# Squares and scaling of four normalizations on ACT, and a gather that keeps pace with the next batch

## The chip, the cores and the metric

The kernel runs on one core of one Trainium2 chip. The metric is the device time of one execution in microseconds. The engines are PE (TensorE, matmuls), DVE (VectorE), ACT (ScalarE), POOL (GpSimd) and SP (the engine that issues most DMAs); each has its own queue of instructions and meets the others at semaphores alone.

## What is computed

Sixteen graphs of 1024 nodes with 64 features pass through four residual layers. Ahead of each stands a normalization with ReLU:

```
h = maximum((x - mean(x)) / sqrt(var(x) + 1e-5), 0)      # over the 64 features of a node
x = x + layer0(h)   # D^-1/2 (A + I) D^-1/2 (h W0), ReLU
x = x + layer1(h)   # concat(h, G h, G^2 h, G^3 h) W^T + b, G = scaled (A + I)
x = x + layer2(h)   # thinned neighbour lists, weighted quantiles of the neighbours' rows, then an MLP
x = x + layer3(h)   # A (h W3) + b
```

The normalizations are called norm0 to norm3. A node has some 4 neighbours besides itself; layer 2 sorts the rows of up to 8 (for a few wide nodes up to 16).

## The kernel before

A batch is one graph. Its x lies as 128 partitions by 8 tiles of 64 features (128x512). The work of five batches is in flight: a *turn* does for batch b (current) layer 0, layer 1, the row lists and the start of layer 2; for c = b - 2 the sort, the quantiles, the MLP and layer 3; for n = b + 1 the load and cast of the adjacency; d = b - 3 gets its last sum and its store. Batch b - 1, between, is what POOL gathers: 72 indirect DMAs (L403), each of 128 rows of 64 features, fetch the neighbours' rows (`slots`) that the sort (L1008 and what follows) reads in the next turn. Turns run from the first load to the last store, so that for most of the kernel every engine does the same sequence once per turn.

The order on each engine is written out by hand in the four loops over `turns`; nothing reorders it. An engine waits on a semaphore, and all that is queued behind waits with it. Buffers that engines hand to each other in turn are numbered by tables at the top of the kernel (TR for the two banks `ps_tr`, KEY for the two halves of `ps_key`, PROD for `ps_prod`, NORM for the normalizations); `prod_full`, `tr_full` and `key_full` count what PE has finished there.

On DVE each operation of a chain waits for the one before it (`step`). A normalization is `norm_stats` (sum L976, centre L977, square L978, sum of squares L979), then a square root of 8 columns on ACT (`deviation`, L465), then `norm_apply` (reciprocal L984, for two of them a factor L986, and ReLU times scale L987). Between the two halves DVE has other work: for norm1 a part of the sort, for the others one list of row keys.

The places that the steps below go by, in the order of a turn:

- the sort (L1008 and on), then `layer0_out` (L1217), which reads lin0 from PE, then norm1, whose result PE transposes (h1), multiplies (lin1) and uses as own weights of v1 (L585);
- `split` (L992, L993) cuts an fp32 result into a bf16 top, a middle and a low part, which PE multiplies with the adjacency (L596, L604) for v1, v2, v3 (layer 1), h0 (layer 0) and h3 (layer 3);
- the row lists: PE makes the keys of 128 nodes in one half of `ps_key` (`row_keys`, L681 to L685), DVE takes the eight largest (`row_list`, L1181); eight such lists per turn;
- the MLP on PE (L772, L775), read by DVE at `add_mlp` (L1248), then norm3, h3 and lin3; norm2 gives `h2`, which SP stores as the table that POOL gathers from; norm0 prepares layer 0 of the next batch;
- `row_numbers` (L1185) releases the gather; `weights` prepares the quantiles;
- `place` (PE L627, DVE L1127) opens the next turn: PE then transposes the adjacency (L568), with ACT copying, and does h0 and lin0, which ends with L615 and is followed by the compaction (L645).

Of the kernel before, what the change touches and what calls it, by code (L numbers as in the profile page):

```python
# [48 lines left out]
def gnn_stack(nc, x_in, adj, nodemask, w_l0, w_l1, b_l1, w1, b1, w2, b2, w_l3, b_l3, out):  # L49
# [38 lines left out]
    FEAT = numbered(turns, [("b", "h1"), ("c", "agg")])  # L88
    NORM = numbered(turns, [("b", "norm1"), ("c", "norm3"), ("b", "norm2"), ("n", "norm0")])

    ctx = ExitStack()
    with ctx:
# [88 lines left out]
        stat = sb("stat", [P, 5, T], f32)  # L181
        deg, s_sum, s_var, s_std, s_rstd = [stat[:, i, :] for i in range(5)]
# [160 lines left out]
        def _(pool):  # L343
# [93 lines left out]
        def _(act):  # L437
# [926 lines left out]
```

## Time and profile before

| | |
|---|---|
| median of 3 runs | 2121.08 us (2119.11 to 2126.35) |
| the profiled execution | 2125.95 us, its span 2124.2 us |
| busy share of the span | DVE 77%, PE 67%, POOL 63%, ACT 22% |
| mean granted TensorE clock | 0.775 |

The span runs from the first to the last instruction of the profiled execution, whose own time has 1.75 us around it. A busy share is an average over stages: DVE is busy for 77% and yet waits for PE at several places of every turn, and PE for DVE. So the rows below follow one turn in order of time, and of each idle stretch show what ended it. "DVEq L1113" as a releaser is the signal that DVE's queue sent at that line.

### The profile page before, as it was taken

The numbers are of one execution on the slowest core, as the hardware profiler recorded it, in microseconds if no ns is written. First come the engines' busy times: TensorE is split into PE (matmuls) and PEld (weight loads), VectorE is DVE, ScalarE is ACT, GpSimd is POOL, SyncE is SP. The second block draws the span as 40 slices with busy tenths as digits, with TensorE's granted clock in tenths as the row PEclk, the third lists the DMA queues.
The fourth block names the chain that finished last, engine by engine and source line by source line (L and its number), as shares of the span: only waits on it lengthen the run. The fifth ranks groups of instructions, "written<-read, shape, count | busy, mean of one in ns | idle before, by whom it ended". The sixth has DMA issues, their size and how long they took to land.

```text
span 2124.2 us, 24253 instructions
## 1 busy us (share of the span) xinstructions
PE 1426.6 (67%) x8885; PEld 818.9 (39%) x8997; DVE 1626.7 (77%) x2443; ACT 460.7 (22%) x756; POOL 1346.1 (63%) x1196
## 2 busy tenths in 40 slices
PE   1867587776768687675858767686876767683304
PEld 1444344343444344343434434344443434441202
DVE  1365888878797987879798887979888797988554
ACT  3321312222131222213122221313222220210000
POOL 2037876758677675857757585875757587676720
PEclk9989688687778878777887877787887777786555
DMA  3123423333232323333232333323233332112220
GB/s 114 60 61 67 81 55 61 73 43 90 21 101 35 71 64 51 81 44 90 24 70 64 51 82 43 91 24 70 64 52 80 44 91 24 26 24 27 26 15 5
DMA packets 106610, 120.13 MB, mean 57 GB/s; under 512 B 71486, under 2 KB 71614, under 8 KB 106430
## 3 DMA queue, kind: packets, MB, share of 16 engines
q0 software_dynamic: 36864, 37.82, 17.4%
q1 hardware_dynamic: 69566, 79.98, 11.9%
q8 instruction: 103, 1.69, 0.3%
q14 instruction: 77, 0.63, 0.1%
HBM read 109.27 MB, written 8.45 MB: 55 GB/s over the span
## 4 chain that ended last, share of the span: by engine, by line
DVE 52%; PE 28%; issue 9%; POOL 8%; DMA 1%; ACT 1%; DVEq 1%; POOLq 0%; SPq 0%; ACTq 0%
PE ps_tr L596 9%; POOL slots L403 7%; DVE lists L1181 5%; DVE slots L1001 5%; PE ps_tr L604 4%; DVE slots L1000 4%; DVE slots L1083 3%; PE ps_misc L775 3%; PE ps_misc L704 2%; PE ps_tr L585 2%; DVE slots L1008 2%; DVE slots L1009 2%; PE ps_prod L615 2%; DVE slots L1034 2%; DVE low L993 2%
## 5 line engine op out<-in xcount | busy, mean ns | idle before, releaser
L403 POOL DMA_INDIRECT slots<-h_rows,row_no x1152 | 1334.3, 1158 | 688.6 <-issue 346.5
L596 PE MATMUL ps_tr<-adj_t,y_mid 128*128 128x512 bf16 x960 | 270.0, 427 | 72.6 <-DVEq L994 65.0
L448 ACT ACTIVATE columns_t<-ps_tr 128x512 f32<-128x512 f32 (+1 forms) x192 | 112.8, 595 | 737.7 <-PE ps_tr L604 547.8
L1181 DVE MAX8 lists<-ps_key 128x8 f16<-128x1024 f32 x128 | 157.7, 1232 | 100.5 <-PE ps_key L685 90.7
L596 PEld LDWEIGHTS ps_tr<-adj_t,y_mid 128*128 128x128 bf16 x1024 | 100.5, 107 | 284.4 <-issue 217.7
L472 ACT ACTIVATE adj_n<-adj_f 128x1024 f16<-128x1024 f32 x128 | 134.4, 1050 | 157.5 <-PE ps_key L649 79.3
L596 PE MATMUL ps_tr<-adj_t,z_mid 128*128 128x512 bf16 x254 | 86.7, 503 | 90.5 <-DVEq L994 90.5
L604 PE MATMUL ps_tr<-adj_t,low 128*64 128x512 bf16 x1024 | 141.3, 400 | 0.0
L465 ACT ACTIVATE stat<-stat,eps_col 128x8 f32<-128x8 f32 x64 | 19.2, 300 | 547.4 <-DVEq L980 547.4
L585 PE MATMUL ps_tr<-h_t,w_l_sb 65*128 65x512 f32 x192 | 134.9, 842 | 3.4 <-ACT columns_t L448 3.4
L578 PE MATMUL ps_tr<-ident_f,h 128*65 128x128 f32 x128 | 29.7, 404 | 157.1 <-DVEq L1282 156.9
L448 ACT ACTIVATE adj_t<-ps_tr 128x1024 bf16<-128x1024 f16 x128 | 119.7, 1032 | 27.8 <-PE ps_tr L568 27.8
L1000 DVE TENSOR_TENSOR slots<-slots 128x2560 f32<-128x2560 f32 (+1 forms) x64 | 116.8, 1825 | 5.3
L681 PE MATMUL ps_key<-select_t,dropped 128*128 128x512 bf16 x210 | 84.3, 472 | 51.3 <-DVEq L1113 41.3
L1001 DVE TENSOR_TENSOR slots<-slots 128x2560 f32<-128x2560 f32 (+1 forms) x64 | 116.3, 1817 | 0.0
L568 PE MATMUL ps_tr<-ident_h,adj_n 128*128 128x128 f16 x1024 | 82.6, 232 | 39.3 <-ACT adj_t L448 39.3
L615 PEld LDWEIGHTS ps_prod<-both_ident,columns_t 128*128 128x128 f32 x768 | 92.0, 192 | 15.3 <-issue 15.3
L1223 DVE TENSOR_TENSOR y_mid<-ps_prod,scales 128x512 f32<-128x512 f32 x48 | 33.2, 691 | 81.0 <-PE ps_prod L615 70.9
L685 PE MATMUL ps_key<-key_diag,adj_t 128*128 128x128 f16 x1024 | 94.2, 246 | 0.0
L615 PE MATMUL ps_prod<-both_ident,columns_t 128*128 128x64 f32 x768 | 91.8, 273 | 0.0
L695 PE MATMUL ps_misc<-parts_w,select_t 128*128 128x64 bf16 x384 | 15.0, 199 | 106.9 <-DVEq L1075 106.9
L685 PEld LDWEIGHTS ps_key<-key_diag,adj_t 128*128 128x128 bf16 x1024 | 77.9, 113 | 22.3 <-issue 12.6
(210 smaller groups left out, 2465.8 us busy)
## 6 DMA issues: line engine op xcount, KB each, us to landing
adj_f<-in_adj SPq DMA_DIRECT2D x128, 512.0 KB, 4.4
slots<-h_rows,row_no POOLq DMA_INDIRECT x1152, 3.1
x<-in_x SPq DMA_DIRECT2D x16, 256.0 KB
h_rows<-h SPq DMA_DIRECT2D x16, 256.0 KB, 2.9
out<-x SPq DMA_DIRECT2D x16, 256.0 KB, 2.9
xc<-in_L_gnn_W SPq DMA_DIRECT2D x1, 64.0 KB
w_sb<-in_L_gnn_W SPq DMA_DIRECT2D x2, 32.0 KB
h_rows<-zeros SPq DMA_DIRECT2D x2, 32.0 KB, 1.5
```

Of the source, the lines that this page charges most:

```text
L403: pool.indirect_dma_start(out=slots[:, slot_of(par, s), t * C:(t + 1) * C], out_offset=None, in_=table[par][:, :], in_offset=bass.Indirect ...
L448: act.activation(dst, view, ACT.Copy, scale=scale).then_inc(tr_free, 1)
L472: act.activation(adj_n[:, t * N:(t + 1) * N], adj_f[:, k % RING, :], ACT.Copy, accum_out=deg[:, t:t + 1]).then_inc(cast_done, 1)
L585: nc.tensor.matmul(tr_bank(f"{name}.{i}", g)[:, :], w_l1_sb[:, part, :], h1_t[:, i * HALF:(i + 1) * HALF], start=True, stop=False)
L596: nc.tensor.matmul(dst[:, :], top_halves(pair_of)[:, j, :], adj_t[g % 3][:, columns[j]], start=(j == 0 and not begun), stop=False)
L604: last = nc.tensor.matmul(dst[rows, :], low_of[:, j, 0:C], adj_t[g % 3][:, columns[j]], start=False, stop=(j >= T - 2))
L615: last = nc.tensor.matmul(ps_prod[:, t * C:(t + 1) * C], columns_t[:, t * P:(t + 1) * P], weights[:, :], start=start, stop=(start or t == ...
L681: nc.tensor.matmul(dst[:, cols], dropped[:, t * P:(t + 1) * P], select_t[g % 3][:, cols], start=True, stop=False)
L685: last = nc.tensor.matmul(dst[:, j * P:(j + 1) * P], adj_t[g % 3][:, j * N + t * P:j * N + (t + 1) * P], key_diag[:, j, :], start=False, s ...
L1000: st.done(v.tensor_tensor(low_to, first, second, ALU.min))
L1001: step(v.tensor_tensor(high_to, first, second, ALU.max))
L1181: step(v.max(out=lists[:, t * SLOTS:(t + 1) * SLOTS], in_=read_key(f"row{t}", g)))
```

## The change

On DVE a normalization becomes `norm_begin` (the sum, and minus the mean: 8 columns) and `norm_scale` (reciprocal, for two a factor, and a shift: 8 columns). ACT gets the rest: `norm_spread` squares the 8 tiles one by one with minus the mean as bias, adds up each row on the way and takes the root; `norm_apply` makes the 8 tiles of ReLU(x * rstd + shift). Each normalization has its own `stat` buffers, and `xc` is no longer used by any.

The places move too. norm2 and norm0 begin right behind `layer1_out`, ahead of the lists 2 and 3; norm3 begins behind `add_mlp` as before; lists 4 to 7 follow each other; `row_numbers` comes ahead of both splits. On PE the keys of rows 6 and 7 move ahead of both halves of h3. On ACT the copy of `select` and the cast of tile 1 change places around norm1's scaling. Five waits go into POOL's gather of batch g, each for a stage of batch g + 1: ahead of tile 2 for lin0, of tile 4 for the copy of `select`, of tile 6 for lin1, of the first wide column for v1 and of the second for v2.

```diff
+    def abreast(full, count):
+        if g + 1 < B:
+            pool.wait_ge(full, count)
     for t in range(T):
+        if t == 2:
+            abreast(prod_full, PROD.get(("lin0", g + 1), 0) + 1)
+        if t == 4:
+            abreast(tr_full, TR.get(("select", g + 1), 0) + 1)
+        if t == 6:
+            abreast(prod_full, PROD.get(("lin1", g + 1), 0) + 1)
...
     landed(0)
+    abreast(prod_full, PROD.get(("v1", g + 1), 0) + 1)
     row(COLS * SLOTS, 0, WIDE_A, 0)
...
+    abreast(prod_full, PROD.get(("v2", g + 1), 0) + 1)
...
-def deviation(name, g):
-    act.wait_ge(var_ready, NORM[name, g] + 1)
-    act.activation(s_std, s_var, ACT.Sqrt, bias=eps_col[:, :], scale=1.0 / C).then_inc(std_ready, 1)
+def norm_spread(name, g, scratch):
+    _, less_mean, var, std = stat_of(name)
+    act.wait_ge(mean_ready, NORM[name, g] + 1)
+    for t in range(T):
+        last = act.activation(scratch[:, t, :], x[g % 4][:, t * C:(t + 1) * C], ACT.Square,
+                              bias=less_mean[:, t:t + 1], accum_out=var[:, t:t + 1])
+    last.then_inc(squared, 1)
+    act.wait_ge(squared, NORM[name, g] + 1)
+    act.activation(std, var, ACT.Sqrt, bias=eps_col[:, :], scale=1.0 / C).then_inc(std_ready, 1)
+
+def norm_apply(name, g, to, ready):
+    rstd, _, shift, _ = stat_of(name)
+    act.wait_ge(rstd_ready, NORM[name, g] + 1)
+    for t in range(T):
+        last = act.activation(to[:, t, :], x[g % 4][:, t * C:(t + 1) * C], ACT.Relu,
+                              bias=shift[:, t:t + 1], scale=rstd[:, t:t + 1])
+    last.then_inc(ready, 1)
...
-def norm_stats(src, scratch):
-    step(v.tensor_reduce(s_sum, tiles(src), AX.X, ALU.add))
-    step(v.scalar_tensor_tensor(tiles(xc), over_c(s_sum), -1.0 / C, tiles(src), ALU.mult, ALU.add))
-    step(v.tensor_tensor(scratch, tiles(xc), tiles(xc), ALU.mult))
-    step(v.tensor_reduce(s_var, scratch, AX.X, ALU.add))
-    dve.sem_inc(var_ready, 1)
+def norm_begin(name, g):
+    total, less_mean, _, _ = stat_of(name)
+    step(v.tensor_reduce(total, tiles(x[g % 4]), AX.X, ALU.add))
+    step(v.tensor_scalar(less_mean, total, -1.0 / C, None, ALU.mult))
+    dve.sem_inc(mean_ready, 1)
...
-    step(v.scalar_tensor_tensor(to, tiles(xc), 0.0, over_c(s_rstd), ALU.max, ALU.mult))
+    step(v.tensor_tensor(shift, less_mean, rstd, ALU.mult))
+    dve.sem_inc(rstd_ready, 1)
```

DVE at the end of a turn, before, from the list of row 3 on (x0 is the x of batch c, x2 that of b; z_mid holds layer 3's input):

```order
L1181 MAX lists<-ps_key 128x8
L1248 TENSOR_TENSOR z_mid<-ps_misc,mask 128x8x64
L1250 TENSOR_TENSOR x0<-x0,z_mid 128x512
L976 TENSOR_REDUCE stat<-x0 128x8
L977 SCALAR_TENSOR_TENSOR xc<-stat,x0 128x512
L978 TENSOR_TENSOR z_mid<-xc 128x8x64
L979 TENSOR_REDUCE stat<-z_mid 128x8
L1181 MAX lists<-ps_key 128x8
L984 RECIPROCAL stat<-stat 128x8
L987 SCALAR_TENSOR_TENSOR z_mid<-xc,stat 128x8x64
L992 TENSOR_TENSOR z_mid<-z_mid 128x8x64
L993 TENSOR_TENSOR low_z<-z_mid 128x8x64
```

The same place now, from the sum with the MLP's result on (stat_norm0 and stat_norm3 are the buffers of these two normalizations):

```order
L1281 TENSOR_TENSOR x0<-x0,z_mid 128x512
L1007 TENSOR_REDUCE stat_norm3<-x0 128x8
L1008 TENSOR_SCALAR stat_norm3<-stat_norm3 128x8
L1014 RECIPROCAL stat_norm0<-stat_norm0 128x8
L1016 TENSOR_TENSOR stat_norm0<-stat_norm0,scales 128x8
L1017 TENSOR_TENSOR stat_norm0<-stat_norm0 128x8
L1212 MAX lists<-ps_key 128x8 x4
L1014 RECIPROCAL stat_norm3<-stat_norm3 128x8
L1017 TENSOR_TENSOR stat_norm3<-stat_norm3 128x8
L1216 TENSOR_SCALAR row_no_f<-lists 128x81
L1217 TENSOR_SCALAR row_no0<-row_no_f 128x81
L1023 TENSOR_TENSOR z_mid<-z_mid 128x8x64
```

Where one list stood between the sum with the MLP's result and the split of layer 3's input, four lists and the row numbers now stand.

PE at the same place, before, from h3's first half to lin3:

```order
L596 MATMUL ps_tr<-adj_t,z_mid 128x512 x8
L604 MATMUL ps_tr<-adj_t,low_z 64x512 x8
L681 MATMUL ps_key<-select_t,dropped 128x512 x2
L683 MATMUL ps_key<-pad_ident,ident_b 128x128
L685 MATMUL ps_key<-key_diag,adj_t 128x128 x8
L596 MATMUL ps_tr<-adj_t,z_mid 128x512 x8
L604 MATMUL ps_tr<-adj_t,low_z 64x512 x8
L681 MATMUL ps_key<-select_t,dropped 128x512 x2
L683 MATMUL ps_key<-pad_ident,ident_b 128x128
L685 MATMUL ps_key<-key_diag,adj_t 128x128 x8
L852 MATMUL ps_prod<-bias_rows,prefix 128x512
L615 MATMUL ps_prod<-w_l_sb,columns_t 128x64 x8
```

The same place now, from the keys of row 6 to lin3:

```order
L715 MATMUL ps_key<-select_t,dropped 128x512 x2
L717 MATMUL ps_key<-pad_ident,ident_b 128x128
L719 MATMUL ps_key<-key_diag,adj_t 128x128 x8
L715 MATMUL ps_key<-select_t,dropped 128x512 x2
L717 MATMUL ps_key<-pad_ident,ident_b 128x128
L719 MATMUL ps_key<-key_diag,adj_t 128x128 x8
L630 MATMUL ps_tr<-adj_t,z_mid 128x512 x8
L638 MATMUL ps_tr<-adj_t,low_z 64x512 x8
L630 MATMUL ps_tr<-adj_t,z_mid 128x512 x8
L638 MATMUL ps_tr<-adj_t,low_z 64x512 x8
L882 MATMUL ps_prod<-bias_rows,prefix 128x512
L649 MATMUL ps_prod<-w_l_sb,columns_t 128x64 x8
```

The keys of the rows 6 and 7 have moved from between and behind the halves of h3 to ahead of them.

ACT around norm1, before, by the cast of tile 0, the root and the casts and copies that follow:

```order
L472 ACTIVATE adj_n,stat<-adj_f 128x1024
L465 ACTIVATE stat<-stat,eps_col 128x8
L472 ACTIVATE adj_n,stat<-adj_f 128x1024
L448 ACTIVATE select_t<-ps_tr 128x1024
L448 ACTIVATE h_t<-ps_tr 65x512 x2
```

The same place now:

```order
L503 ACTIVATE adj_n,deg<-adj_f 128x1024
L484 ACTIVATE h,stat_norm<-x,stat_norm 128x64 x8
L488 ACTIVATE stat_norm<-stat_norm,eps_col 128x8
L465 ACTIVATE select_t<-ps_tr 128x1024
L494 ACTIVATE h<-x,stat_norm 128x64 x8
L503 ACTIVATE adj_n,deg<-adj_f 128x1024
```

Eight squares stand between the cast of tile 0 and the root, and eight scalings ahead of the cast of tile 1 and the copies of h1.

## Rows read from the trace of the kernel before

**Rows 1.** Chain of work that ended last: start us, us, what.

```profile
233.47 2.82 DVE slots L1008
...
1211.24 2.82 DVE slots L1008
...
1825.67 2.83 DVE slots L1008
```

**Rows 2.** Timeline of DVE, 1290 to 1331: start, us, line, operation [idle before <-releaser].

```profile
1290.02 2.61 DVE L1181 MAX8 lists<-ps_key 128x8 f16<-128x1024 f32 x2 [4.04 <-PE ps_key L685]
...
1303.71 0.69 DVE L1248 TENSOR_TENSOR z_mid<-ps_misc,mask 128x512 f32<-128x512 f32 x1 [2.91 <-PE ps_misc L775]
...
1324.01 0.20 DVE L1185 TENSOR_SCALAR row_no_f<-lists 128x81 f32<-128x81 f16 x1
...
1330.98 0.17 DVE L1127 TENSOR_TENSOR place<-ps_key,wide 128x8 f32<-128x8 f32 x1
```

**Rows 3.** Timeline of PE, 1243 to 1341.

```profile
1243.33 3.73 PE L585 MATMUL ps_tr<-h_t,w_l_sb 65*128 65x512 f32 x4
1251.28 3.19 PE L596 MATMUL ps_tr<-adj_t,y_mid 128*128 128x512 bf16 x7 [4.22 <-DVEq L994]
...
1297.55 1.03 PE L681 MATMUL ps_key<-select_t,dropped 128*128 128x512 bf16 x2 [1.82 <-DVEq L1113]
...
1312.25 3.57 PE L596 MATMUL ps_tr<-adj_t,z_mid 128*128 128x512 bf16 x8 [5.36 <-DVEq L994]
...
1317.11 0.60 PE L681 MATMUL ps_key<-select_t,dropped 128*128 128x512 bf16 x2
...
1318.05 1.89 PE L596 MATMUL ps_tr<-adj_t,z_mid 128*128 128x512 bf16 x8
...
1324.05 0.17 PE L627 MATMUL ps_key<-wide,prefix 128*128 128x8 bf16 x1
...
1338.99 2.00 PE L615 MATMUL ps_prod<-w_l_sb,columns_t 128*128 128x64 f32 x16
```

**Rows 4.** Timeline of DVE, 1225 to 1238: layer0_out and norm1.

```profile
1225.35 0.69 DVE L1217 SCALAR_TENSOR_TENSOR y_mid<-ps_prod,scales 128x512 f32<-128x512 f32 x1
...
1226.91 0.69 DVE L976 TENSOR_REDUCE stat<-x 128x8 f32<-128x512 f32 x1
...
1229.09 0.69 DVE L979 TENSOR_REDUCE stat<-y_mid 128x8 f32<-128x512 f32 x1
...
1236.34 0.69 DVE L987 SCALAR_TENSOR_TENSOR h<-xc,stat 128x512 f32<-128x512 f32 x1
```

**Rows 5.** Groups of ACT, each shape apart: count | busy us, mean ns | idle before.

```profile
L448 ACT ACTIVATE columns_t<-ps_tr 128x512 f32<-128x512 f32 x160 | 95.5, 597 | 547.8 <-PE ps_tr L604 547.8
...
L487 ACT ACTIVATE merged<-ps_misc,b_sb 128x512 f32<-128x512 f32 x32 | 22.0, 687 | 73.6 <-PE ps_misc L704 73.6
...
L477 ACT ACTIVATE root<-stat 128x8 f32<-128x8 f32 x16 | 3.3, 209 | 0.5
```

**Rows 6.** Timeline of ACT, 1222 to 1275.

```profile
1222.16 1.06 ACT L472 ACTIVATE adj_n<-adj_f 128x1024 f16<-128x1024 f32 x1 [5.29 <-PE ps_key L649]
...
1239.71 1.04 ACT L472 ACTIVATE adj_n<-adj_f 128x1024 f16<-128x1024 f32 x1
...
1240.75 1.04 ACT L472 ACTIVATE adj_n<-adj_f 128x1024 f16<-128x1024 f32 x1
...
1274.26 1.07 ACT L448 ACTIVATE columns_t<-ps_tr 64x512 f32<-64x512 f32 x2 [3.99 <-PE ps_tr L578]
```

**Rows 7.** The page's group of gathers: busy us, mean ns of one | idle before.

```profile
L403 POOL DMA_INDIRECT slots<-h_rows,row_no x1152 | 1334.3, 1158 | 688.6 <-issue 346.5
```

**Rows 8.** Timeline of POOL, the last gather of that turn.

```profile
1307.91 0.94 POOL L403 DMA_INDIRECT slots<-h_rows,row_no  x1 [0.30 <-issue]
```

**Rows 9.** Stretches: us, PE busy (count), granted clock, DMA share, GB/s.

```profile
1297.50:1303.70 6.20, 6.15 (x29) 0.50 0.17 27
...
1318.00:1321.00 3.00, 2.92 (x20) 1.00 0.80 183
```

More of the change, by code:

```diff
@@ L87, in gnn_stack @@
     PARTS = numbered(turns, [("b", "v1"), ("b", "v2"), ("b", "v3"), ("c", "h3"), ("n", "h0")])
-    FEAT = numbered(turns, [("b", "h1"), ("c", "agg")])
-    NORM = numbered(turns, [("b", "norm1"), ("c", "norm3"), ("b", "norm2"), ("n", "norm0")])
+    NORM = numbered(turns, [("b", "norm1"), ("b", "norm2"), ("n", "norm0"), ("c", "norm3")])
     ctx = ExitStack()
@@ L180, in gnn_stack @@
         w_l1_rows = xc[0:C, 0:(DEPTH + 1) * C]
-        stat = sb("stat", [P, 5, T], f32)
-        deg, s_sum, s_var, s_std, s_rstd = [stat[:, i, :] for i in range(5)]
+        deg = sb("deg", [P, T], f32)[:, :]
+        stat = {name: sb(f"stat_{name}", [P, 4, T], f32) for name in ("norm0", "norm1", "norm2", "norm3")}
         s_root = h_rows[:, :, C]
@@ L253, in tr_bank, with stat_of @@
             return ps_tr[TR[name, g] % 2]
+        def stat_of(name):
+            total_rstd, less_mean, var_shift, std = [stat[name][:, i, :] for i in range(4)]
+            return total_rstd, less_mean, var_shift, std
         def settle(engine):
@@ L528, in _ @@
                     half_of("v3", b, 1, columns_t[:, :])
-                if c is not None:
-                    deviation("norm3", c)
                 if b is not None:
-                    deviation("norm2", b)
-                if c is not None:
-                    half_of("h3", c, 0, columns_t[:, :])
+                    norm_spread("norm2", b, tiles(h2[b % 2]))
+                if n is not None:
+                    norm_spread("norm0", n, y)
                 if b is not None:
+                    norm_apply("norm2", b, tiles(h2[b % 2]), h2_ready)
                     own_rows(b)
                 if c is not None:
-                    half_of("h3", c, 1, columns_t[:, :])
+                    norm_spread("norm3", c, z)
+                    norm_apply("norm3", c, z, z_ready)
                 if n is not None:
-                    deviation("norm0", n)
+                    norm_apply("norm0", n, y, y_ready)
+                if c is not None:
+                    halves("h3", c, columns_t[:, :])
         @block.tensor
@@ L1276, in _ @@
                     layer0_out(b)
-                    norm_stats(x[b % 4], y)
+                    norm_begin("norm1", b)
                 if c is not None:
@@ L1309, in _ @@
                     layer1_out(b)
+                    norm_begin("norm2", b)
+                if n is not None:
+                    dve.wait_ge(x_loaded, (n + 1) * 16)
+                    norm_begin("norm0", n)
+                if b is not None:
                     wide_lists(b)
@@ L1314, in _ @@
                 row_lists(3, 4)
+                if b is not None:
+                    norm_scale("norm2", b)
                 if c is not None:
                     add_mlp(c)
-                    norm_stats(x[c % 4], z)
-                row_lists(4, 5)
+                    norm_begin("norm3", c)
+                if n is not None:
+                    norm_scale("norm0", n, d0[n % 2])
+                row_lists(4, 8)
                 if c is not None:
-                    norm_apply("norm3", c, z)
-                    split(z_mid, low_z)
-                if b is not None:
-                    norm_stats(x[b % 4], tiles(h2[b % 2]))
-                row_lists(5, 6)
-                if b is not None:
-                    norm_apply("norm2", b, tiles(h2[b % 2]))
-                    dve.sem_inc(h2_ready, 1)
-                row_lists(6, 7)
-                if n is not None:
-                    dve.wait_ge(x_loaded, (n + 1) * 16)
-                    norm_stats(x[n % 4], y)
-                row_lists(7, 8)
+                    norm_scale("norm3", c)
                 if b is not None:
                     row_numbers(b)
+                if c is not None:
+                    dve.wait_ge(z_ready, c + 1)
+                    split(z_mid, low_z)
                 if n is not None:
-                    norm_apply("norm0", n, y, d0[n % 2])
+                    dve.wait_ge(y_ready, n + 1)
                     split(y_mid, low)
```

38 lines of the change are left out of this document (18 added, 20 removed).

## Prediction

> **What bounds the kernel now.** I read the chain of work that ended last first, in order of time: one instruction, the first sort of a batch (L1008), comes back once per turn. From 233.47 (batch 0) to 1825.67 (batch 13) it comes 13 times more, so a turn takes (1825.67 - 233.47) / 13 = 122.5 us [rows 1]. All below is a walk through the turn that starts at 1211.24; the next such sort is then due at 1333.7.
>
> Next I read the timelines of DVE and PE in that turn, for what ended each idle time. Neither engine is the bound alone: PE waits 4.22, 1.82 and 5.36 us for DVE, DVE waits 4.04 and 2.91 for PE [rows 2, 3]. The turn is a ring that runs through both, and only what lies on it counts. Three pieces matter. First, the sort up to the first row list at 1290.02. Second, from there to the start of layer 3 (h3, 1312.25). Third, from h3 over lin3 to the next turn's place (1324.05) and then the sort. PE's stages from place to the end of lin0 (1324.05 to 1338.99 + 2.00 = 1340.99, so 16.9 us) are beside the ring: DVE reads lin0 only 14.1 us after the sort began (1225.35 against 1211.24), that is at 1347.8, 6.8 us after it is there [rows 1 to 4]. That reserve will be used up below.
>
> **What DVE loses.** A normalization is now five full-width instructions, 0.73 us from start to start ((1229.09 - 1226.91) / 3), plus small ones [rows 4]. The change leaves one of the five and adds two of 8 columns (minus mean, shift), near 0.2 us each by the small row_no_f, plus a signal [rows 2]. That is 4 x 0.73 - 0.45 = 2.45 us less for each of four, 9.8 us of DVE per turn. Only the part on the ring is a gain.
>
> **What ACT gets.** Per normalization 8 squares with a column as bias and a row sum, one Sqrt as before, and 8 Relus with two columns, each on 128x64. No such row exists, so I bound them. The 8-column root without operand columns takes 0.209, the 512-column copy 0.597, so 64 columns take about 0.25. The Relu with a bias column takes 0.09 more than the copy, so the square is 0.34 and the new Relu 0.43 [rows 5]. Neighbours overlap: two 0.59 copies end 1.07 after the first began, 0.1 less than their sum, and two casts with row sums start 1.04 apart, their full duration [rows 6]. So 8 squares occupy 8 x 0.34 = 2.7 us, 8 Relus 8 x 0.33 + 0.1 = 2.75. The low end is 0.24 per Relu, if columns cost nothing. The high end, without any overlap and with a read of 0.1 to 0.2 behind each square, is 0.53 and 0.43. I take the middle values, since they go by instructions of the same kind.
>
> **Piece one: norm1.** Minus mean is there about 1 us after 1226.91. The squares stand behind the cast of tile 0, now at 1222.16 [rows 6]. It waits for the compaction behind lin0, which comes 6.5 us later against the sort (below), so it starts near 1228.7 and ends at 1229.7. Squares and root end at 1232.8. DVE meanwhile does the four sort instructions that now stand between statistics and apply, and gets to the scaling at 1234.0, so the squares are hidden with 1.2 us to spare. Three small instructions and 2.75 us of Relus give h1 at 1237.4, where it now is at 1236.34 + 0.69 = 1237.0 [rows 4]. This 0.4 us of delay is hidden too: PE's own weights for v1 end at 1247.06 and PE then waits 4.22 for DVE's split [rows 3], which now comes 2.45 earlier. That leaves 4.22 - 2.45 - 0.4 = 1.4 us. So piece one gains **2.45 us**. The cast of tile 1 moves behind norm1, and with it SP's load of tile 3 (a ring of two); the loads end some 6 us later and are first needed by the degrees, two stages further on. The copy of select moves ahead of the Relus and is hidden by DVE's small steps.
>
> **Piece two: row lists, norm2, norm0, norm3.** From 1290.02 = R. Two starts of a normalization (norm2, norm0), 1.0 us each, now stand ahead of the row 2 list, so row 3's keys on PE begin 2.0 later, R + 9.5 instead of R + 7.5 [rows 3]. The mlp behind them is read 6.16 later (1303.71 - 1297.55) [rows 2, 3]: R + 15.7. Adding it to x takes 1.6, the start of norm3 1.0, the scaling of norm0 0.75: R + 19.0. Then four lists in a row, 1.4 each (2.61 for two, plus signals) [rows 2], R + 24.6. They cannot run quite so close, since ps_key has two halves and the keys of rows 6 and 7 wait for one to be read. Such keys take 0.94 (1317.11 to 1318.05) at the high clock and 2.0 at the low one [rows 3], and hold DVE up by 0 to 1.8 us in all; I take 0.5, near the faster row, as PE has work without pause there: R + 25.1. Scaling of norm3 0.5, Relus 2.75, split 1.5 and two hand-overs 0.3: h3 starts at R + 30.1, where it now starts at R + 22.2, **7.9 us later**. So norm3's Relus are on the ring, and all four lists are ahead of h3. The Relus of norm2 end near R + 16 and those of norm0 right behind norm3's, during h3's first half; SP's store of h2 and ACT's copy of it into the slots come some 10 us earlier than now, in queues that stand idle there, and cost nothing.
>
> **Piece three.** From h3 to place now 11.8 us, with the keys of rows 6 and 7 in between (0.94 + 0.8) [rows 3]. These have moved ahead, so 10.1: place at R + 40.2 instead of R + 34.0. DVE is through with both splits and the weights by then and waits for place. From place's read to the sort it is 1333.7 - 1330.98 = 2.7 [rows 1, 2], plus 0.3 for place: sort at R + 43.2 instead of R + 43.7, a gain of **0.5 us**. What DVE saves in norm0, norm2 and norm3 thus comes back nearly whole as its wait for place. The other arm: lin0 ends at R + 40.2 + 16.9 = R + 57.1, and DVE wants it at R + 43.2 + 14.1 = R + 57.3. The 6.8 us of reserve are gone, just; anything more on PE there counts in full.
>
> **Pool.** The row numbers are out at R + 26 instead of R + 34. Fourteen gathers of 1.25 later Pool waits for lin0 of the next batch, some 13 us. The other four stages are long done by the time their waits come. Behind the wait stand 58 gathers, 1.16 + 0.30 each, 84.7 us [rows 7] (the last ends now at 1307.91 + 0.94 [rows 8]): they end 98 us after the sort, and the sort that reads them is at 119.5. The waits cost nothing while these 21 us hold.
>
> **The sum.** A turn: -2.45 - 0.5 = -2.95, times 13 = -38.4 us. After batch 13's sort the last row numbers come 2.45 + 8, less the norm0 that this turn lacks (net 1.1), so 9.4 us earlier, and the last gather and sort with them. Exposed normalizations get longer by about 3 us each (2.7 + 2.75 + small steps, against four full-width steps): norm3 at the very end +3, norm0 and norm1 at the start, less the shorter row lists there, +3. Together -38.4 - 9.4 + 6 = -41.8 us. The profiled execution took 2125.95 (span 2124.2) and would take 2084. The median of the runs is 2121.08, 4.9 below it, so I forecast **2079 us**. Piece two's waits at 0 and 1.8 give 2073 and 2096; Relus at 0.24 give 2066.
>
> The Trainium skill ("ScalarE: Activation LUTs", Rules for kernel authors) says to use VectorE and not ScalarE for relu, add and mul. By it each normalization only gets longer, and with four of them on the ring the change would lose. Rows 4 and 6 agree on the length of one (3 us more); no run here shows it yet for these instructions.
>
> **Rivals.**
> (a) ACT's short instructions cost more, the case of that rule. Each 0.1 us more on squares and Relus adds 0.8 for norm3's Relus and 1.6 for norm1, less the 1.4 of cover. At the high ends (+0.2, +0.1) a turn changes by -1.2, about 2114 us. From +0.18 on both the turn is longer than now; at +0.30, as long again as the whole short Sqrt, it is +2.9 a turn and longer edges: about **2170**, slower. Against it: the overlap in rows 6. Chance 0.09, half of it slower.
> (b) PE stays at its low level in the third piece. h3's first 8 matmuls take 3.57, its second 8 take 1.89 [rows 3]: the granted clock is 0.50 (1.2 GHz) in the mlp's stretch, and 1.00 (2.4 GHz) at the second half [rows 9]. Should the rise come after the second half, +2.0 a turn, 2107; after lin3 too, +3.8, some 2130. It loses from +2.95. For it: PE idles as long ahead of h3 as now. Against it: h3 is the same dense work, and the rise came within it. Chance 0.13.
> (c) More is gained: row 3's keys and the mlp, both at the low level now [rows 9], run at the high one (-3), with cheap Relus: 2033 to 2060. Chance 0.12.
> (d) The waits on Pool bind, or the change does nothing for the ring (DVE's time all turns into waits): 2118 and up. Chance 0.04.
>
> **How the numbers follow.** Forecast 0.62. A measurement here can tell 0.3% (6 us). Faster: 0.62 + 0.12 + 0.05 of (b) + 0.03 of (a) = 0.82; same 0.07 from (b), (d) and (a); slower 0.11. The range 2040 to 2117 holds the forecast, half of (c), and the milder ends of (a) and (b): 0.79.
>
> **What would show it.** Turns near 119.5; squares 0.34 and Relus 0.33 apart; h3 some 30 us after the first row list; DVE waiting for place about 5 us; lin0 read with no reserve; Pool idle some 13 us behind its fourteenth gather, and not ahead of the sort. A turn of 122 or more, DVE idle ahead of norm1's or norm3's scaling, or PE at the low level in lin3 would make the forecast wrong.

## The result, and the profile after

| | before | after |
|---|---|---|
| median | 2120.09 us (2111.84 to 2137.70, 10 runs) | 2056.20 us (2041.63 to 2066.89, 10 runs) |
| the profiled execution, its span | 2125.95, 2124.2 us | 2060.29, 2058.5 us |
| busy: DVE, PE, POOL, ACT | 77%, 67%, 63%, 22% | 72%, 69%, 62%, 39% |
| mean granted TensorE clock | 0.775 | 0.800 |

The ratio is 0.9689, 95% interval 0.9653 to 0.9725: 64 us faster, where 42 were forecast. By the profiled executions it is 65.7 us, and the chain of work that ended last shows where (start us, us, what):

```profile
240.12 2.83 DVE slots L1039
...
1184.37 2.82 DVE slots L1039
...
1299.38 2.82 DVE slots L1039
...
1974.65 2.83 DVE slots L1039
```

The first sort comes 6.6 us later than before (240.12 against 233.47, [rows 1]) and the last 68.6 earlier (DVE's timeline of before has it at 2043.2); from there to the end it takes 2.9 longer (83.9 against 81.0). The thirteen turns from batch 0 to batch 13 went from 122.48 to 117.47 us each, 65.0 in all; the two short ones behind them give 10.1. So 6.6 - 65.0 - 10.1 + 2.9 = -65.6.

**One turn.** DVE's timeline in the turn that starts at 1184.37 (start, us, line, operation [idle before <-releaser]), which answers to [rows 2, 4]:

```profile
1198.48 0.69 DVE L1248 SCALAR_TENSOR_TENSOR y_mid<-ps_prod,scales 128x512 f32<-128x512 f32 x1
...
1200.04 0.69 DVE L1007 TENSOR_REDUCE stat_norm<-x 128x8 f32<-128x512 f32 x1
1200.76 0.17 DVE L1008 TENSOR_SCALAR stat_norm<-stat_norm 128x8 f32<-128x8 f32 x1
...
1207.06 0.20 DVE L1014 RECIPROCAL stat_norm<-stat_norm 128x8 f32<-128x8 f32 x1
...
1255.70 2.61 DVE L1212 MAX8 lists<-ps_key 128x8 f16<-128x1024 f32 x2 [0.73 <-PE ps_key L719]
...
1271.89 0.69 DVE L1279 TENSOR_TENSOR z_mid<-ps_misc,mask 128x512 f32<-128x512 f32 x1 [2.36 <-PE ps_misc L809]
...
1275.24 5.37 DVE L1212 MAX8 lists<-ps_key 128x8 f16<-128x1024 f32 x4
...
1284.04 0.69 DVE L1023 TENSOR_TENSOR z_mid<-z_mid 128x512 f32<-128x512 f32 x1 [2.29 <-ACT z_mid L494]
...
1296.67 0.17 DVE L1158 TENSOR_TENSOR place<-ps_key,wide 128x8 f32<-128x8 f32 x1 [4.80 <-PE ps_key L663]
```

ACT in the same turn, norm1's last square, the root and its Relus:

```profile
1205.51 0.33 ACT L484 ACTIVATE h<-x,stat_norm 128x64 f32<-128x64 f32 x1
...
1205.96 0.30 ACT L488 ACTIVATE stat_norm<-stat_norm,eps_col 128x8 f32<-128x8 f32 x1
...
1207.76 2.76 ACT L494 ACTIVATE h<-x,stat_norm 128x64 f32<-128x64 f32 x8 [0.59 <-DVEq L1018]
```

The squares are over before DVE comes back from the sort (the reciprocal at 1207.06 waits for nothing), so they are hidden, and norm3's Relus are not: DVE waits 2.29 us for them at 1284.04. DVE's saving in the last part of the turn comes back as its wait of 4.80 for place. PE, which answers to [rows 3]:

```profile
1216.76 3.73 PE L619 MATMUL ps_tr<-h_t,w_l_sb 65*128 65x512 f32 x4
1221.06 2.77 PE L630 MATMUL ps_tr<-adj_t,y_mid 128*128 128x512 bf16 x7 [0.58 <-DVEq L1025]
...
1265.72 1.03 PE L715 MATMUL ps_key<-select_t,dropped 128*128 128x512 bf16 x2 [1.82 <-DVEq L1144]
...
1268.18 3.67 PE L809 MATMUL ps_misc<-w_sb,merged 128*128 128x64 f32 x16
...
1285.66 3.57 PE L630 MATMUL ps_tr<-adj_t,z_mid 128*128 128x512 bf16 x8 [6.59 <-DVEq L1025]
...
1291.02 2.14 PE L630 MATMUL ps_tr<-adj_t,z_mid 128*128 128x512 bf16 x7
...
1296.22 0.17 PE L661 MATMUL ps_key<-wide,prefix 128*128 128x8 bf16 x1
```

Of the 4.22 us that PE waited ahead of v1, 0.58 are left; h3 starts 29.96 us behind the first row list (1285.66 - 1255.70), and place 40.5.

**Means over the turns.** The table has the start of the named instruction in the timelines, as a mean over the 13 turns from batch 0 to batch 13 of the one profiled execution of each kernel; R is the first row list.

| | before | after | forecast |
|---|---|---|---|
| sort to v2's read (L1254, the third) | 62.68 | 59.73, -2.95 | -2.45 |
| v2's read to R | 15.95 | 14.54, -1.41 | 0 |
| R to the mlp's read | 13.70 | 16.12 | 15.7 |
| R to h3 on PE | 22.26 | 30.09 | 30.1 |
| h3 to place on PE | 11.85 | 9.93 | 10.1 |
| R to the next sort | 43.85 | 43.20, -0.65 | -0.5 |

The second row was not foreseen. In before, the list came 16.5 us after v2's read in eleven turns and 13.2 in two; after, 13.2 in nine, 16.4 in one and 18.1 in three. The stretches show why: first one of before, then two of after (us, PE busy, PEld, DVE, ACT and POOL busy, each with its count, granted clock, DMA share, GB/s).

```profile
1273.57:1290.02 16.45, 15.82 (x62) 6.09 (x64) 11.12 (x32) 3.64 (x6) 12.34 (x14) 0.79 0.22 26
```

```profile
1242.53:1255.70 13.17, 12.71 (x62) 5.46 (x64) 11.14 (x32) 3.64 (x6) 9.96 (x11) 1.00 0.23 26
1358.10:1376.20 18.10, 17.49 (x62) 6.48 (x64) 11.12 (x32) 3.64 (x6) 13.70 (x15) 0.72 0.21 27
```

The same 62 matmuls and the same DVE time, but PE's granted clock is at 2.4 GHz throughout, or for a part of the stretch at 1.2; below these are its high and its low level. DVE has some 11 us of work there and waits for PE at the end, so the list comes as late as PE lets it.

### The profile page after: what moved, and what is told of

It reads as the page before. It is cut to its first block, busy times and chain, and to the rows that moved or that the text cites. A ratio compares the mean times of both kernels' runs of the same rounds, so it can differ in the third digit from the quotient of the medians.

```text
span 2058.5 us, 25735 instructions
## 1 busy us (share of the span) xinstructions
PE 1415.9 (69%) x8885; PEld 818.9 (40%) x8997; DVE 1475.2 (72%) x2315; ACT 811.8 (39%) x2292; POOL 1280.1 (62%) x1196
## 4 chain that ended last, share of the span: by engine, by line
DVE 43%; PE 34%; issue 8%; POOL 8%; ACT 5%; DMA 2%; DVEq 1%; POOLq 0%; SPq 0%; ACTq 0%
PE ps_tr L630 11%; POOL slots L407 7%; DVE lists L1212 6%; PE ps_tr L638 5%; DVE slots L1031 4%; DVE slots L1032 4%; PE ps_prod L649 3%; DVE slots L1114 3%; PE ps_misc L809 3%; PE ps_tr L619 2%; DVE stat_norm L1007 2%; ACT z_mid L494 2%; PE ps_misc L738 2%; DVE slots L1039 2%; DVE slots L1040 2%
## 5 line engine op out<-in xcount | busy, mean ns | idle before, releaser
L407 POOL DMA_INDIRECT slots<-h_rows,row_no x1152 | 1268.3, 1101 | 685.6 <-issue 340.4
L630 PE MATMUL ps_tr<-adj_t,y_mid 128*128 128x512 bf16 x960 | 262.7, 418 | 21.4 <-DVEq L1025 14.6
L484 ACT ACTIVATE h<-x,stat_norm 128x64 f32<-128x64 f32 x256 | 85.1, 334 | 127.2 <-DVEq L1009 127.2
L715 PE MATMUL ps_key<-select_t,dropped 128*128 128x512 bf16 x224 | 89.5, 477 | 65.8 <-DVEq L1144 58.6
L619 PE MATMUL ps_tr<-h_t,w_l_sb 65*128 65x512 f32 x192 | 128.3, 804 | 3.4 <-ACT columns_t L465 3.4
L494 ACT ACTIVATE h<-x,stat_norm 128x64 f32<-128x64 f32 x256 | 88.2, 427 | 48.9 <-DVEq L1018 48.9
L602 PE MATMUL ps_tr<-ident_h,adj_n 128*128 128x128 f16 x1024 | 78.0, 224 | 42.3 <-ACT adj_t L465 42.3
L1254 DVE TENSOR_TENSOR y_mid<-ps_prod,scales 128x512 f32<-128x512 f32 x48 | 33.2, 691 | 93.9 <-PE ps_prod L649 69.3
L719 PE MATMUL ps_key<-key_diag,adj_t 128*128 128x128 f16 x1024 | 98.8, 253 | 0.0
L630 PEld LDWEIGHTS ps_tr<-adj_t,z_mid 128*128 128x128 bf16 x256 | 28.1, 119 | 163.8 <-issue 153.1
```

Source lines behind the costliest of these rows:

```text
L407: pool.indirect_dma_start(out=slots[:, slot_of(par, s), t * C:(t + 1) * C], out_offset=None, in_=table[par][:, :], in_offset=bass.Indirect ...
L494: last = act.activation(to[:, t, :], x[g % 4][:, t * C:(t + 1) * C], ACT.Relu, bias=shift[:, t:t + 1], scale=rstd[:, t:t + 1])
L619: nc.tensor.matmul(tr_bank(f"{name}.{i}", g)[:, :], w_l1_sb[:, part, :], h1_t[:, i * HALF:(i + 1) * HALF], start=True, stop=False)
L630: nc.tensor.matmul(dst[:, :], top_halves(pair_of)[:, j, :], adj_t[g % 3][:, columns[j]], start=(j == 0 and not begun), stop=False)
L719: last = nc.tensor.matmul(dst[:, j * P:(j + 1) * P], adj_t[g % 3][:, j * N + t * P:j * N + (t + 1) * P], key_diag[:, j, :], start=False, s ...
```

## The experiments

Two theories of the 24 us that were not foreseen (65.7 - 41.8). *Terms:* the forecast's terms are right, and the rest is PE's granted clock between v2's read and R. *Size:* a term is wrong, of norm1 or of what moved. Means over the same 13 turns, in us:

| | ratio to before, 95% | sort to v2 | v2 to R | R to h3 | R to sort | turn |
|---|---|---|---|---|---|---|
| before | 1 | 62.68 | 15.95 | 22.26 | 43.85 | 122.48 |
| after | 0.9689 (0.9653 to 0.9725) | 59.73 | 14.54 | 30.09 | 43.20 | 117.47 |
| no waits on Pool | 0.9638 (0.9615 to 0.9660) | 60.57 | 14.54 | 29.99 | 42.75 | 117.86 |
| norm1 alone | 0.9883 (0.9840 to 0.9925) | 60.16 | 16.32 | 22.18 | 43.76 | 120.24 |
| all but norm1 | 0.9849 (0.9810 to 0.9889) | 63.48 | 13.92 | 29.92 | 42.70 | 120.10 |
| before, PE busy behind v2 | 0.9816 (0.9790 to 0.9843) | 62.83 | 13.16 | 22.27 | 43.76 | 119.75 |
| after, PE busy behind v2 | 0.9590 (0.9558 to 0.9622) | 60.23 | 13.16 | 30.04 | 43.10 | 116.50 |
| before, PE busy ahead of h1 | 0.9962 (0.9938 to 0.9985) | 62.98 | 15.94 | 22.27 | 43.94 | 122.86 |
| norm1's Relus twice | 0.9959 (0.9934 to 0.9984) | 61.48 | 16.96 | 30.21 | 43.05 | 121.48 |
| norm3 early | 0.9592 (0.9552 to 0.9633) | 60.91 | 15.05 | 27.77 | 41.09 | 117.06 |
| PE busy at three places | 0.9528 (0.9490 to 0.9567) | 59.75 | 13.16 | 29.53 | 42.12 | 115.04 |
| the last two together | 0.9137 (0.9092 to 0.9183) | 59.79 | 13.17 | 25.24 | 36.20 | 109.16 |
| and PE busy ahead of h1 | 0.9155 (0.9112 to 0.9198) | 59.83 | 13.16 | 25.26 | 36.22 | 109.21 |

**The waits on Pool.**

```diff
 def abreast(full, count):
-    if g + 1 < B:
-        pool.wait_ge(full, count)
+    pass
```

> The change without POOL's five waits; the gather then runs on without a pause. Clock theory (the gain beyond the forecast is that PE is at its low level less often between DVE's read of v2 and the first row list: 13.2 us without, 16.5 with 6.8 us at the low level, 18.1 with 10.2): the waits matter only in so far as they shift nothing on the ring, so the time stays at 2056 within 0.5%, POOL's idle of 10 to 12 us behind the fourteenth gather goes away, and the gather ends about 12 us earlier. Rival (the waits keep the gathers out of the way of DVE and PE, and that is the gain beyond the forecast): the stretch from v2's read to the first list is 16.5 again in most turns, and the time goes back to 2075 or more.

2056.48 us, and a turn of 117.86 against 117.47: the waits cost nothing that shows on the ring. By the ratios (0.9638 against 0.9689, each to runs of before at its own time) a cost of some 11 us in all is not excluded. POOL's timeline after shows the wait that binds, between the fourteenth gather and the fifteenth:

```profile
1299.33 0.95 POOL L407 DMA_INDIRECT slots<-h_rows,row_no  x1 [0.30 <-issue]
1313.43 0.94 POOL L407 DMA_INDIRECT slots<-h_rows,row_no  x1 [13.16 <-PE ps_prod L649]
```

**Norm1 alone, and all but norm1.** The first is the kernel before with squares and Relus of norm1 on ACT, and ACT's order around them as in the change; the second, whose edit on DVE is shown, is the kernel after with the full-width steps of norm1 on DVE again:

```diff
-norm_begin("norm1", b)
+old_stats(x[b % 4], y)
...
-norm_scale("norm1", b, s_root)
+old_apply(b, h_rows[:, :, 0:C], s_root)
```

> The kernel before with norm1 alone done as in the change; norm0, norm2, norm3, the row lists, PE's order and POOL as before. Forecast and clock theory: from the sort to DVE's read of v2 59.8 us instead of 62.7 (DVE's work alone), from the first row list to the next sort 43.85 as before; from v2's read to the first list 13.2 or 16.5, by the clock. So 13 turns give -38 us if the share of turns at the low level stays (2083), and up to -74 us if none is left (2047). Rival (norm1's longer way over ACT is on the ring): from the sort to v2's read less than 2 us shorter.

> The changed kernel with norm1 done as in the kernel before, on DVE; norm0, norm2, norm3 and all that is moved stay changed. Theory one (the gain is that of norm1 and of PE's granted clock behind it; the rest gives 0.5 us a turn and the earlier last gather): from the sort to the read of v2 as in the kernel before (62.7 us, 59.7 in the changed kernel), from the first row list to the next sort as in the changed kernel (43.2), and between v2's read and the first row list again 16.5 in nearly every turn (14.6 on average in the changed kernel): about 13 x -0.6 - 10 + 6, so 8 to 14 us less than the kernel before, ratio 0.993 to 0.997. Theory two (the stretch from v2's read to the first row list got shorter by what moved elsewhere, and not by norm1): that stretch stays near 14.6, 13 x 1.4 us more gained, ratio near 0.986.

Norm1 alone takes 2.52 us off the way to v2's read, as forecast, and leaves the stretch behind it about as it was (16.32); in all it is 27 us faster (2107.18 against 2134.30), where 38 were forecast for an unchanged share of the low level. All but norm1 makes the way to v2's read 0.8 longer, for a reason that no run shows, and takes 2.0 off the stretch behind it: 13.2 us in ten of its thirteen turns. So the second theory of that run holds, and not the first; its ratio of 0.9849 is near that theory's 0.986. One of these turns:

```profile
1138.13:1151.30 13.17, 12.71 (x62) 5.46 (x64) 11.15 (x32) 3.64 (x6) 9.96 (x11) 1.00 0.25 26
```

The two halves make 2.24 and 2.38 us a turn, the whole 5.0.

**PE kept busy behind v2.** In both kernels six matmuls, whose results are overwritten, are put where PE waits for DVE's result of the quantiles:

```diff
+def keep_busy(name, g, n):
+    tr_turn(name, g)
+    for _ in range(n):
+        nc.tensor.matmul(tr_bank(name, g)[:, :], ident_b[:, :], adj_t[g % 3][:, 0:HALF],
+                         start=True, stop=True)
...
+    keep_busy("agg.0", c, 6)
     transpose_features("agg", c, ...)
```

> The kernel before with one addition: PE runs six bf16 matmuls of 128x512 into the free bank of ps_tr while it waits for agg, behind v2, their result overwritten. Clock theory: PE is then not at its low level in the stretch from v2's read to the first list in any turn, 13.2 to 13.5 us instead of 16.5 in 11 of 13 turns, so -33 us and 2085 to 2090. Rival (something else makes that stretch long, such as a DMA or the order on DVE): 16.5 stays, 2120 or a little more.

> The changed kernel with the same six matmuls. Clock theory: the four of 13 turns with 16.4 to 18.1 us go to 13.2 to 13.5, -16 us, 2040; the turns then vary less than from 115 to 124. Rival: nothing changes there, 2056.

The list now comes 13.2 us after v2's read in every turn of both kernels. PE of the second, with the six in the place of its wait of 1.20, and then the stretch in the first kernel and in the second:

```profile
1110.70 1.46 PE L609 MATMUL ps_tr<-adj_t,ident_b 128*128 128x512 bf16 x6
1112.06 1.03 PE L618 MATMUL ps_tr<-ident_f,z_mid 128*64 128x128 f32 x8
```

```profile
1139.25:1152.41 13.16, 12.86 (x63) 5.44 (x64) 11.14 (x31) 3.64 (x6) 10.11 (x11) 1.00 0.23 27
1112.01:1125.17 13.16, 12.92 (x64) 5.46 (x64) 11.12 (x31) 3.64 (x6) 9.96 (x11) 1.00 0.21 28
```

More work on PE makes the kernel before 1.8% faster. And with that stretch equal in both, what the change itself does is left: 119.75 - 116.50 = 3.25 us a turn, where the prediction summed 2.95, and 2095.98 - 2046.32 = 49.7 us in all, where it summed 41.8. In the thirteen turns the change gave 65.0 us where 38.4 were forecast, and with that stretch equal it gives 42.2: 23 of the 27 us that were not foreseen there are gone when the level is held, 18 of them (13 x 1.41) in this stretch alone. This settles it for *terms* in the turns. Behind them the two short turns give 14.2 for 9.4, and start and end cost 3.8 for 6, by the profiled executions of these two runs; no run takes these apart.

The Trainium skill ("Perfetto Trace Analysis", Matmul Optimizations) says that TensorE's power follows its use and that matmuls should run back to back. The first of these two runs agrees, with a granted clock of 1.00 in the stretch: of the 38 us that the six matmuls saved in the kernel before (2134.30 against 2095.98), 13 x (15.95 - 13.16) = 36 are this stretch.

**Why the level falls less often after.** Could it be that PE is busy longer ahead of h1, since lin0 now comes later? The kernel before with 27 such matmuls there:

> The kernel before, with 27 matmuls whose results are overwritten on PE behind the transposes of select, so that PE is busy until some 20 us behind the sort, as it is in the changed kernel, where lin0 comes later. It asks why PE is so seldom at its low granted level between v2's read and the first row list in the changed kernel (4 turns of 13, 11 before). Theory one (it is the later end of PE's work ahead of h1, which puts off both the fall of the granted clock and its rise): the low level begins near 21 us behind the sort and not at 13.6, the first row list comes 13.2 us after v2's read in most turns, a turn 1 to 2.5 us shorter, ratio 0.98 to 0.99. Theory two (it has nothing to do with the work ahead of h1): 16.5 us in most turns as before, ratio 0.997 to 1.003. Theory three (the added matmuls run at the low level and delay h1): h1 and all behind it later, ratio over 1.01.

```profile
1113.94 6.85 PE L575 MATMUL ps_tr<-adj_t,ident_b 128*128 128x512 bf16 x26 [0.22 <-issue]
1125.46 1.87 PE L584 MATMUL ps_tr<-ident_f,h 128*65 128x128 f32 x8 [4.68 <-DVEq L1289]
```

PE is busy to 21.7 us behind the sort (1120.79 - 1099.1). By the granted clock the low level that lasts into v1 did begin later, 23 to 31 us behind the sort where it is 11 to 17 in before, but it ended some 44 us behind the sort in nearly every turn, as before, and the list comes 16.5 us or more after v2's read in ten of thirteen turns: no. The waits on Pool are not it either (14.54 with and without). What sets it stays open.

**Norm1's Relus twice.** Eight more Relus ahead of norm1's own, into a tile that nothing reads, to measure their cover:

```diff
+    for t in range(T):
+        act.activation(spare[:, t, :], x[b % 4][:, t * C:(t + 1) * C], ACT.Relu,
+                       bias=shift[:, t:t + 1], scale=rstd[:, t:t + 1])
     norm_apply("norm1", b, h_rows[:, :, 0:C], h1_ready)
```

> The changed kernel with eight more Relus in norm1, ahead of its own, into a tile that nothing reads: h1 comes 8 x 0.334 = 2.65 us later. This measures the cover of norm1's Relus, which the prediction put at 1.4 us. Theory one (cover 1.4): v1 is read 1.25 us later, 13 x 1.25 = 16 us and about 5 more at the start: the changed kernel plus 16 to 22 us, ratio to the kernel before near 0.978. Theory two (h1 is covered altogether by PE's own weights for v1 and the split): no change. Theory three (no cover): 2.65 a turn, plus 34 to 40 us, ratio near 0.987. PE's share of low granted clock behind v2 may shift the sum by 10 us either way, so the distance from the sort to v1's read decides.

V2's read came 61.48 - 59.73 = 1.75 later, v1's likewise, so 2.65 - 1.75 = 0.9 us were covered and not 1.4; the 0.58 of PE's wait above says the same. But the time rose by far more than the forecast of 16 to 22 us (0.9959 - 0.9689 of 2130.59, some 57 us): a turn by 4.0, since the stretch behind v2 rose from 14.54 to 16.96, with 13.2 in one turn only. One of its turns:

```profile
1155.13:1173.23 18.10, 17.46 (x62) 6.52 (x64) 11.13 (x32) 3.64 (x6) 13.68 (x15) 0.72 0.23 26
```

So with a delay of 1.75 us the low level was back in twelve of thirteen turns. The delay alone does not set it: in the run of all but norm1 v2 is read later still (63.48 us behind the sort), and the low level is there in three turns. The gain in this stretch can be credited to no single edit.

**Norm3 early.** DVE's scaling of norm3 between the lists 5 and 6:

```diff
-row_lists(4, 8)
+row_lists(4, 6)
 norm_scale("norm3", c)
+row_lists(6, 8)
```

> The changed kernel with one thing moved: DVE's scaling of norm3 stands between the lists 5 and 6 and not behind list 7, so that ACT makes norm3's Relus while DVE takes the lists 6 and 7. Theory one (piece two of the prediction: norm3's 2.75 us of Relus and 0.5 us of scaling are on the ring, all four lists ahead of them): h3 starts about 2.7 us earlier (near 27.4 us behind the first row list, 30.1 in the changed kernel), place on PE and the next sort as much earlier, a turn 2.7 shorter, in all about 13 x 2.7 = 35 us less than the changed kernel, ratio to the kernel before near 0.952. Theory two (something else, such as the keys of rows 6 and 7 or the other arm with lin0, is late next): h3 earlier, but the sort at the same distance or lin0 read late; less than 10 us of gain. Theory three (PE comes to h3 at its low granted level for longer): about half the gain.

h3 came 2.3 earlier and the next sort 2.1 (41.09 against 43.20), so norm3's Relus were on the ring as the prediction has it. But from the sort to R it took 1.7 longer. In six turns (two after) DVE had to wait for lin0, as in this one, and in six (four after) the level fell behind v2:

```profile
1082.11 0.69 DVE L1248 SCALAR_TENSOR_TENSOR y_mid<-ps_prod,scales 128x512 f32<-128x512 f32 x1 [1.48 <-PE ps_prod L649]
```

In the profiled execution, the slowest of its four runs, a turn is only 0.4 shorter than after; by the ratios (0.9592 against 0.9689) the run gains some 21 us, where theory one has 35. So norm3's step was read rightly, and what its removal would bring was not: lin0 was late next, as theory two has it, and the low level took a part, as theory three has it, though behind v2 and not at h3.

**PE busy at three places.** Besides the six behind v2, seven and five ahead of row 3's keys, and sixteen ahead of h3:

> The changed kernel with PE kept busy by matmuls whose results are overwritten, at three places where it waits for DVE: six behind v2 (as in the run that did this alone), seven and five around the quantiles' result ahead of row 3's keys, sixteen ahead of h3. Theory one (the low granted level costs time on the ring at all three places): behind v2 the first row list always comes 13.2 us after v2's read; row 3's keys and the mlp run at the high level, the mlp read near 13.2 us behind the first list (16.1 in the changed kernel); h3 to place 8 us instead of 9.9; a turn near 112, in all 60 to 80 us less than the changed kernel, 1980 to 2000, ratio near 0.935. Theory two (the low level at the mlp is hidden, as DVE has the lists to do; only h3's first half counts): 13 x (1.3 + 2) = 43 us less, ratio near 0.95. Theory three (added matmuls delay what PE has to do, or the granted level falls with more work): no gain over the run with six alone (ratio 0.959), or slower.

2030.72 us. The mlp was read 13.4 to 14.3 us behind R in five turns and 16.0 to 16.4 in eight, and h3 to place took 9.4 us, not 8. The added matmuls did not fill the waits: in a turn with the mlp's read at 16.2, PE still waits 2.66 us between the two groups ahead of row 3's keys, and 3.14 us behind the sixteen ahead of h3, and the low level follows both:

```profile
1126.15 0.18 PE L713 MATMUL ps_key<-over_b,prefix 128*128 128x1 bf16 x1 [2.66 <-DVEq L1214]
...
1130.61 3.67 PE L815 MATMUL ps_misc<-w_sb,merged 128*128 128x64 f32 x16
...
1148.10 3.06 PE L636 MATMUL ps_tr<-adj_t,z_mid 128*128 128x512 bf16 x7 [3.14 <-DVEq L1039]
```

The time lies by the second theory's number, but not for its reason, since the mlp does count where the level holds: the next sort comes 40.1 to 41.6 us behind R in those five turns, and 42.5 to 43.4 in the eight.

**The two together**, with more matmuls ahead of row 3's keys (fourteen and six, and twelve ahead of h3), and a run with twenty more ahead of h1:

```diff
     row_keys(b, 2)
+    keep_busy("h3.0", c, 14)
     count_over(b)
+    keep_busy("h3.0", c, 6)
     row_keys(b, 3)
...
+    keep_busy("h3.0", c, 12)
     turned_half("h3", c, 0, z_mid, low_z)
```

> The changed kernel with norm3's scaling between the lists 5 and 6 and PE kept busy by matmuls whose results are overwritten at three places: six behind v2, fourteen and six around the quantiles' sum ahead of row 3's keys, twelve ahead of h3. Theory one (the gains add up, since the early scaling shortens the stretch behind the lists and the matmuls take the low level away that ate its gain): first row list always 13.2 us after v2's read, the mlp read at 13 to 14 us behind the first list, h3 at 24 to 26, the next sort at 38, a turn near 111: 70 to 80 us less than the changed kernel, ratio near 0.93. Theory two (lin0 is late next, as its reserve is used up): layer0_out at 15.5 to 17 us behind the sort in all turns, ratio 0.94 to 0.95. Theory three (the granted level does not rise at the mlp): ratio near 0.945.

> As the run with norm3's scaling early and PE kept busy at three places, with twenty more such matmuls ahead of h1. Theory one (the low level ahead of v1 costs time on the ring: h1's transposes, lin1 and the own weights take 1.9, 3.7 and 3.7 us there): lin1 read near 31.5 us behind the sort where it is 34.6 in the changed kernel, a turn some 3 us shorter than without the twenty, 35 to 40 us in all. Theory two (DVE's split or ACT's copies are late next): 1 us or less a turn. Theory three (the level falls all the same and the twenty take 8.6 us): h1 some 3 us later, slower by 30 to 40 us.

The first took **1951.16 us (1949.91 to 1957.81)**, ratio 0.9137: more than its best theory gave, and faster than both kernels. Its stretches from R to h3 and from h3 to place, and then PE's timeline in them:

```profile
1081.01:1106.31 25.30, 19.83 (x142) 12.15 (x144) 20.56 (x37) 17.63 (x76) 18.68 (x20) 0.93 0.47 75
1106.31:1114.00 7.69, 7.69 (x49) 3.97 (x50) 4.50 (x15) 1.32 (x3) 5.86 (x7) 1.00 0.55 35
```

```profile
1084.90 2.97 PE L609 MATMUL ps_tr<-adj_t,ident_b 128*128 128x512 bf16 x13
...
1092.38 2.00 PE L815 MATMUL ps_misc<-w_sb,merged 128*128 128x64 f32 x16
...
1106.31 1.89 PE L636 MATMUL ps_tr<-adj_t,z_mid 128*128 128x512 bf16 x8 [0.44 <-DVEq L1039]
```

The mlp's 16 matmuls take 2.00 us, where they took 3.67 after (at 1268.18, above), and its read comes 13.42 us behind R in place of 16.12 (-2.7); norm3 early gives 2.1, and h3 to place takes 7.77 in place of 9.93 (-2.2): 7.0 together, the 43.20 - 36.20 of the table. Its turns lie between 108.5 and 110.5 us.

Twenty more ahead of h1 give nothing (1956.16 us; its interval overlaps that of the run without them). PE there, with the low level still at lin1 (3.68 us at a granted clock of 0.50) and the wait for DVE's split behind it:

```profile
1028.93 4.26 PE L609 MATMUL ps_tr<-adj_t,ident_b 128*128 128x512 bf16 x19
...
1036.71 3.68 PE L841 MATMUL ps_prod<-w_l_sb,h_t 65*128 65x64 f32 x16 [0.85 <-ACT h_t L465]
...
1046.32 1.01 PE L636 MATMUL ps_tr<-adj_t,y_mid 128*128 128x512 bf16 x2 [2.42 <-DVEq L1040]
```

## Why the prediction was right in sign and short in size

- **The ring and its pieces two and three** held. Piece two came out at 30.09 for 30.1 (h3), piece three at 43.20 for 43.2 (the sort). That piece two fits to 0.01 is luck: in the turn above, the starts of norm2 and norm0 took 2.5 us for 2.0, so that the mlp was read 0.5 late, and the four lists took 5.5 for 5.6 + 0.5. DVE waits 4.80 for place where about 5 were forecast, POOL 13.16 behind its fourteenth gather where 13 were, and both are off the ring. Lin0 has no reserve, as forecast: DVE reads it 14.1 us behind the sort in eleven turns and must wait for it in two (15.6).
- **Piece one is the step that failed:** "piece one gains 2.45 us". It gained 4.36, in two parts. Up to v2's read 2.95, of which norm1 alone makes 2.52; where the other 0.4 comes from no run shows. And 1.41 behind it, where the prediction had no term: it followed the waits up to v1 and took the rest as unchanged, though [rows 9] had shown that the level differs between stretches and it asked for PE's level only in piece three and at the mlp (rivals b and c). 13 x (1.41 + 0.50) = 25 us of the turns' 65.
- **The start** was the second miss by the profiled executions: 3 us forecast, 6.6 measured. Its size is uncertain: before with PE busy behind v2 does the same as before up to the first sort, and has it at 239.35 and not 233.47; four runs that do the same as after up to there have it between 239.0 and 244.4. What is norm1's shows in the first turn: h1 is there 11.65 us after layer0_out starts reading lin0, where before it took 6.46, so 5.2 longer for the 3 that the prediction gave to an exposed normalization. ACT's and PE's timelines after show where:

```profile
66.41 1.06 ACT L503 ACTIVATE adj_n<-adj_f 128x1024 f16<-128x1024 f32 x1 [5.29 <-PE ps_key L683]
...
67.47 0.33 ACT L484 ACTIVATE h<-x,stat_norm 128x64 f32<-128x64 f32 x1
```

```profile
74.24 1.94 PE L612 MATMUL ps_tr<-ident_f,h 128*65 128x128 f32 x8 [6.83 <-ACT h L494]
```

  Minus the mean is there at 64.9, but the squares stand behind the cast of tile 0, which waits for PE's compaction: 2.6 us in the queue. In a full turn the sort hides this, at the start nothing does. The prediction saw the queue in the full turn and left it out at the edge. The end (+2.9 for +3) and the last gather (-10.1 for -9.4) came as forecast.
- **The cover of norm1's Relus** was 0.6 to 0.9 us and not 1.4; that alone moved nothing.
- **ACT's prices** (0.34 and 0.33 apart forecast) were met, and rival (a) fell. All shapes of ACT apart (count | busy us, mean ns | idle before), which answers to [rows 5, 6]:

```profile
L494 ACT ACTIVATE h<-x,stat_norm 128x64 f32<-128x64 f32 x256 | 88.2, 427 | 48.9 <-DVEq L1018 48.9
L484 ACT ACTIVATE h<-x,stat_norm 128x64 f32<-128x64 f32 x256 | 85.1, 334 | 127.2 <-DVEq L1009 127.2
L484 ACT ACTIVATION_READ_ACCUMULATOR h<-x,stat_norm 128x1 f32 x256 | 47.8, 187 | 0.0
```

- **Rivals b and c.** h3's second half ran mostly at the high level (2.14 for 7 matmuls), and h3 to place was shorter than forecast: not b. The time lies in the band of c, 2033 to 2060, but not by its mechanism: the mlp stayed at the low level (read at 16.12) and the Relus cost what was forecast. Right by another cause is no support for it; the run with the two together shows what c's mechanism brings, 2.7 us a turn at the mlp.
- The rule from the Trainium skill ("ScalarE: Activation LUTs", Rules for kernel authors) to do relu and multiplication on VectorE, for which that row names bf16 (the tiles here are fp32), went the other way here, at a ratio of 0.9689: each normalization did get longer, and the kernel faster, as norm2 and norm0 are hidden, norm1 mostly, and DVE's time on the ring was what mattered.

## What to carry to other kernels

A stretch that no edit touches can change by more than the edit, as PE's level did here behind v2 (1.75 us of delay came with 2.4 us more there): ask of every stretch on the critical path at which level it runs, not only of the ones that are moved. Try filling PE's waits on that path with matmuls early: behind v2 they cost nothing that shows and held the level in every turn, so that the gain of an edit could be read without its changes; at the mlp they did so only once enough of the waits was filled, and ahead of h1 they brought nothing. And an instruction that is moved to an idle engine stands behind that engine's queue: look at the edges too, where nothing hides it.

## What the runs showed of the hardware that was not expected

- Between v2's read and R, PE has the same work and the same wait (1.20 us, 1.56 in three of the 39 turns) before, after and in the run of all but norm1, and yet it takes 13.2, 16.5 or 18.1 us. In the kernel before, v2 was read 17.6 us after the level had last risen in the two turns of 13.2, and 18.2 to 18.7 us after it in the eleven of 16.5. After, it was 17.6 to 18.0 in five of the nine turns of 13.2, but 19.2 to 19.5 in the other four, and 18.2 to 19.4 in the four turns of 16.4 to 18.1, so this is no simple rule.
- Eight squares with a column as bias and a row sum each start 0.33 us apart, although each is followed by a read of the sum of 0.187 us: most of that read lies beside its neighbours. Eight Relus with two columns take 2.76 us, 0.33 apart for a duration of 0.427.
